# A ring of 29 probability chunks, score bursts eleven ahead of the aggregation, and q and k split by GpSimd

### What does this kernel compute?

```python
q, k, v = x @ Wq.T + bq, x @ Wk.T + bk, x @ Wv.T        # x (8, 1024, 64)
score = softmax(einsum('bnc,bmc->bnm', q, k), axis=1)   # over n
score = einsum('bnm,mc->bnc', score, adj)               # adj (1024, 1024)
y = x + einsum('bnm,bmc->bnc', score, v)
out = (y - mean(y)) / sqrt(var(y) + 1e-5)               # over the 64 channels
```

### What was edited?

`probs` becomes a ring of 29 chunks over all batches instead of three whole batches of 8; two fewer tiles elsewhere (one buffer of `x_half`, a smaller DMA scratch of 1024 and a shorter filler) make the room. Eleven score bursts instead of nine run before the first aggregation, with ten adjacency pieces of equal size between them. The aggregation's bursts have 3, 2 and 3 chunks, with the mixing of the batch before behind the 2; at the end, where no scores are left, it stands behind the first burst. ScalarE moves the projection from PSUM to `qk_raw`, and GpSimd makes the high and the low part from there; only the first batch's are made as before. There are nine warm-up matmuls instead of eight, on a constant that is there from the start and not on the zeros that VectorE writes.

```diff
...
 PROJECT_AT = 4
-WARM_UPS = 8
-HEAD = 3
+WARM_UPS = 9
+RING = 29
+KEPT = 4
 LAST = B - 1
-LATER_ADJ = ((3, 0, 24), (4, 0, 12), (4, 12, 24), (5, 0, 14), (5, 14, 24), (6, 0, 12), (6, 12, 24), (7, 0, 24))
+LATER_ADJ = tuple((group, first, first + 12) for group in range(EARLY_ADJ, NCH) for first in (0, 12))
 LAST_PARTS = (range(0, 3), range(3, 4))
...
 SCORE_BURSTS = (range(0, 2), range(2, 5), range(5, 8))
-AGG_BURSTS = (range(0, 2), range(2, 5), range(5, 8))
-FIRST_AGG_BURSTS = (range(0, 3), range(3, 6), range(6, 8))
+AGG_BURSTS = (range(0, 3), range(3, 5), range(5, 8))
+ALL_BURSTS = [(batch, i) for batch in range(B) for i in range(len(SCORE_BURSTS))]
+AHEAD = len(LATER_ADJ) + 1
 def bits(ap):
...
         w_qk_low = sb("w_qk_low", [P, P], F32R)
-        x_half = sb("x_half", [P, 2, BANK])
+        x_half = sb("x_half", [P, BANK])
         x_high = sb("x_high", [P, BANK], F32R)
...
         qk_low = sb("qk_low", [P, 2, HALVES, BANK], F32R)
+        qk_raw = sb("qk_raw", [P, HALVES, BANK])
         k_high = sb("k_high", [P, 2, BANK], F32R)
         k_low = sb("k_low", [P, 2, BANK], F32R)
...
         BURSTS = len(AGG_BURSTS)
-        def agg_bursts(b):
-            return FIRST_AGG_BURSTS if b == 0 else AGG_BURSTS
+        def mixed_at(b):
+            return 1 if AHEAD + b * BURSTS < len(ALL_BURSTS) else 0
+        def place(b, j):
+            return (b * NCH + j) % RING
         def rows(h):
             return slice(h * C, (h + 1) * C)
...
             double_k(2)
...
             double_k(3)
+            load_x(5)
             load_x_own(0)
             for b in range(LAST):
-                if b + HEAD + 2 < B:
-                    load_x(b + HEAD + 2)
+                if b + 4 < B:
+                    double_k(b + 4)
+                if b + 6 < B:
+                    load_x(b + 6)
                 load_x_own(b + 1)
-                if b + HEAD + 1 < B:
-                    double_k(b + HEAD + 1)
                 if b > 0:
...
             store(LAST - 1)
...
                     pe.wait_ge(ax_copied, 2)
                 elif j == 3 and batch + 1 < B:
-                    pe.wait_ge(qk_split, (batch + 1) * HALVES + HALVES)
+                    pe.wait_ge(qk_moved, (batch + 1) * HALVES)
                 elif j == 3:
                     pe.wait_ge(exp_done, (batch - 1) * NCH + 7)
...
                 pe.wait_ge(agg_copied, b + 1)
                 mix(range(HALF_K), acc[:, b % 2, :]).then_inc(mixed, 1)
-            pe.wait_ge(zeros_set, 1)
+            idle = nc.const_aps.tensor(0.0, [P, P], F32)
             for _ in range(WARM_UPS):
-                nc.tensor.matmul(acc[:, 0, 0:P], zeros[:, :], zeros[:, :], start=True, stop=True)
+                nc.tensor.matmul(acc[:, 0, 0:P], idle, idle, start=True, stop=True)
             early_adj_times_x()
-            for b in range(HEAD):
-                for i in range(BURSTS):
-                    score_burst(b, i)
-                    if b * BURSTS + i < len(LATER_ADJ):
-                        adj_times_x(*LATER_ADJ[b * BURSTS + i])
+            for n in range(AHEAD):
+                score_burst(*ALL_BURSTS[n])
+                if n < len(LATER_ADJ):
+                    adj_times_x(*LATER_ADJ[n])
             for b in range(LAST):
-                scored = b + HEAD <= B
-                if b > 0 and scored:
-                    mix_batch(b - 1)
                 for i in range(BURSTS):
                     aggregate(b, i)
-                    if i == 0 and not scored:
+                    if b > 0 and i == mixed_at(b):
                         mix_batch(b - 1)
-                    if b + HEAD < B:
-                        score_burst(b + HEAD, i)
+                    n = AHEAD + b * BURSTS + i
+                    if n < len(ALL_BURSTS):
+                        score_burst(*ALL_BURSTS[n])
             pe.wait_ge(last_divided, 1)
             pe.wait_ge(exp_done, B * NCH)
...
                     act.wait_ge(ax_ready, group - ADJ_BUFS + 1)
                 nc.scalar.activation(adj_high[:, n % ADJ_BUFS, :], adj_raw[:, n, :], ACT.Copy).then_inc(adj_rounded, 1)
-            def round_qk(batch, h):
+            def round_first_qk(h):
+                act.wait_ge(projected, 1)
+                nc.scalar.activation(qk_high[:, 0, h, :], projection(0)[:, h, :], ACT.Identity,
+                                     bias=bias[:, h:h + 1]).then_inc(qk_rounded, 1)
+            def move_qk(batch, h):
                 act.wait_ge(projected, batch + 1)
                 if batch > 1:
-                    act.wait_ge(scores_ready, (batch - 1) * NCH)
-                nc.scalar.activation(qk_high[:, batch % 2, h, :], projection(batch)[:, h, :], ACT.Identity,
-                                     bias=bias[:, h:h + 1]).then_inc(qk_rounded, 1)
+                    act.wait_ge(qk_split, batch * HALVES)
+                nc.scalar.activation(qk_raw[:, h, :], projection(batch)[:, h, :], ACT.Identity,
+                                     bias=bias[:, h:h + 1]).then_inc(qk_moved, 1)
             def exp(batch, j):
-                par = batch % HEAD
-                if batch >= HEAD:
-                    burst = [j in chunks for chunks in agg_bursts(batch - HEAD)].index(True)
-                    act.wait_ge(aggregated, (batch - HEAD) * BURSTS + burst + 1)
-                elif batch == HEAD - 1 and j >= EARLY_ADJ:
-                    act.wait_ge(adj_split, j - EARLY_ADJ + 1)
+                kept = batch % KEPT
+                n = batch * NCH + j
+                if n >= RING:
+                    b, chunk = divmod(n - RING, NCH)
+                    burst = [chunk in chunks for chunks in AGG_BURSTS].index(True)
+                    act.wait_ge(aggregated, b * BURSTS + burst + 1)
+                elif n >= RING - LATER:
+                    act.wait_ge(adj_split, n - (RING - LATER) + 1)
                 act.wait_ge(max_done, batch * NCH + j + 1)
-                nc.scalar.activation(probs[:, par, j, :], buffer_of(j)[:, :, :].rearrange("p h m -> p (h m)"),
-                                     ACT.Exp, bias=neg_max[:, par, j:j + 1],
-                                     accum_out=sums[:, par, j:j + 1]).then_inc(exp_done, 1)
+                nc.scalar.activation(probs[:, place(batch, j), :], buffer_of(j)[:, :, :].rearrange("p h m -> p (h m)"),
+                                     ACT.Exp, bias=neg_max[:, kept, j:j + 1],
+                                     accum_out=sums[:, kept, j:j + 1]).then_inc(exp_done, 1)
             def exps(batch, i):
...
                         for h in range(HALVES):
-                            round_qk(batch + 1, h)
+                            move_qk(batch + 1, h)
             act.wait_ge(zeros_set, 1)
             nc.scalar.activation(idle_mark[:, 0:1], zeros[:, 0:1], ACT.Exp)
...
                         if b > 0:
...
                         nc.scalar.activation(agg[:, :], acc[:, b % 2, :], ACT.Copy).then_inc(agg_copied, 1)
-                    if b + HEAD < B:
-                        exps(b + HEAD, i)
+                    n = AHEAD + b * BURSTS + i
+                    if n < len(ALL_BURSTS):
+                        exps(*ALL_BURSTS[n])
             nc.scalar.activation(idle_mark[:, 1:2], zeros[:, 0:1], ACT.Sqrt)
...
             def maximum(batch, j):
                 dve.wait_ge(scores_ready, batch * NCH + j + 1)
-                nc.vector.tensor_reduce(neg_max[:, batch % HEAD, j:j + 1],
+                nc.vector.tensor_reduce(neg_max[:, batch % KEPT, j:j + 1],
                                         buffer_of(j)[:, :, :].rearrange("p h m -> p (h m)"), AX_X, ALU.max,
                                         negate=True).then_inc(max_done, 1)
-            def maxima(batch, i):
+            def maxima(batch, i, add=None):
                 for j in SCORE_BURSTS[i]:
                     maximum(batch, j)
-                    if j == 0 and batch > HEAD:
-                        residual(batch - HEAD - 1)
-            def split_next_qk(batch):
-                if batch + 1 < B:
-                    for h in range(HALVES):
-                        split_qk(batch + 1, h)
+                    if add is not None and j == SCORE_BURSTS[i][0]:
+                        residual(add)
             def reciprocals(batch):
                 dve.wait_ge(exp_done, batch * NCH + NCH)
-                nc.vector.reciprocal(recip[:, batch % 2, :], sums[:, batch % HEAD, :]).then_inc(recip_done, 1)
+                nc.vector.reciprocal(recip[:, batch % 2, :], sums[:, batch % KEPT, :]).then_inc(recip_done, 1)
             def residual(b):
                 dve.wait_ge(mixed, b + 1)
...
             for k in range(NCH):
...
             for h in range(HALVES):
-                split_qk(0, h)
+                split_first_qk(h)
             for group in EARLY_ORDER:
                 copy_ax(group)
-            for b in range(HEAD):
-                for i in range(BURSTS):
-                    maxima(b, i)
-                    if i == 0:
-                        split_next_qk(b)
```

(137 more changed lines are left out.)

### Where does the old version spend its time?

How to read it: one execution, slowest core, us unless ns; L and a number is a source line. 1 busy time by engine, 2 the same in 40 slices (tenths; PEclk the granted TensorE clock), 3 DMA queues, 4 the chain that set the end, 5 groups by cost and what they waited for, 6 DMA issues and landing times.

```text
span 172.6 us, 3277 instructions
## 1 busy us (share of the span) xinstructions
PE 166.5 (96%) x1248; PEld 107.6 (62%) x1248; DVE 127.7 (74%) x256; ACT 105.4 (61%) x183; POOL 71.8 (42%) x66
## 2 busy tenths in 40 slices
PE   7999999999999999999999999999999999999980
PEld 7888888878787899445455654454563444343560
DVE  1359395988798884778779969988996899335543
ACT  4567407687698861886955867786586498012223
POOL 0799990633605420041040634280073046827143
PEclk9999999999999999999999999999999999999997
DMA  5999871600340142307016034303501101212111
GB/s 156 341 394 400 224 285 44 138 0 4 69 115 0 26 102 63 123 13 169 0 27 159 0 111 115 81 2 111 134 4 61 61 0 62 65 63 59 61 66 61
DMA packets 9344, 17.13 MB, mean 99 GB/s; under 512 B 1264, under 2 KB 2672, under 8 KB 9328
## 3 DMA queue, kind: packets, MB, share of 16 engines
q1 hardware_dynamic: 9184, 16.72, 32.4%
q10 hardware_dynamic: 144, 0.20, 0.3%
HBM read 10.62 MB, written 2.10 MB: 74 GB/s over the span
## 4 chain that ended last, share of the span: by engine, by line
PE 96%; DVE 2%; ACT 1%; issue 0%; DVEq 0%
PE acc L462 29%; PE scores L374 28%; PE acc L447 16%; PE scores L389 7%; PE acc L489 4%; PE acc L389 3%; PE scores L336 3%; PE acc L473 3%; PE acc L499 2%; DVE stats L776 1%; PE scores L473 1%; ACT y L636 0%; DVE y L771 0%; DVE moments L783 0%; PE scores L489 0%
## 5 line engine op out<-in xcount | busy, mean ns | idle before, releaser
L565 ACT ACTIVATE probs<-scores,neg_max 128x1024 f32<-128x1024 f32 x64 | 71.5, 1117 | 38.3 <-DVE neg_max L674 38.3
L674 DVE TENSOR_REDUCE neg_max<-scores 128x1 f32<-128x1024 f32 x64 | 75.0, 1215 | 11.3 <-PE scores L374 11.3
L462 PE MATMUL acc<-probs,ax_scaled 128*64 128x512 f32 x224 | 51.5, 597 | 0.0
L462 PEld LDWEIGHTS acc<-probs,ax_scaled 128*64 128x64 f32 x224 | 14.9, 136 | 26.2 <-issue 25.9
L846 POOL TENSOR_TENSOR ax_scaled<-ax,recip 128x512 f32<-128x512 f32 (+2 forms) x8 | 7.5, 938 | 48.2 <-DVE recip L691 38.8
L374 PE MATMUL scores<-qk_high 64*128 64x512 f32 x64 | 27.0, 422 | 0.0
L374 PE MATMUL scores<-qk_high,k_high 64*128 64x512 f32 x64 | 26.9, 421 | 0.0
L374 PE MATMUL scores<-qk_high,k_low 64*128 64x512 f32 x64 | 24.9, 389 | 0.0
L374 PE MATMUL scores<-qk_high,qk_low 64*128 64x512 f32 x64 | 24.9, 389 | 0.0
L374 PE MATMUL scores<-qk_low,k_high 64*128 64x512 f32 x64 | 24.9, 388 | 0.0
L374 PE MATMUL scores<-qk_low,qk_high 64*128 64x512 f32 x64 | 24.8, 388 | 0.0
(11 more groups left out here) (80 smaller groups left out, 256.1 us busy)
## 6 DMA issues: line engine op xcount, KB each, us to landing
adj_raw<-adjT SPq DMA_DIRECT2D x5, 512.0 KB, 6.4
x_nodes<-xn SPq DMA_DIRECT2D x8, 256.0 KB, 5.1
x_half<-xT SPq DMA_DIRECT2D x8, 256.0 KB, 3.0
k_high<-qk_high SPq DMA_DIRECT2D x16, 128.0 KB, 2.3
k_low<-qk_low SPq DMA_DIRECT2D x16, 128.0 KB, 2.4
x_own<-x_rows SPq DMA_DIRECT2D x8, 256.0 KB, 2.6
out<-normed SPq DMA_DIRECT2D x7, 256.0 KB, 2.0
early_raw<-adj_early SPq DMA_DIRECT2D x8, 192.0 KB, 4.8
```

The lines of the kernel that those rows point to most:

```text
L462: last = nc.tensor.matmul(acc[rows(h), b % 2, :], ax_scaled[:, b % 2, j, :], probs[:, b % HEAD, j, h * BANK:(h + 1) * BANK], start=(j == 0 ...
L565: nc.scalar.activation(probs[:, par, j, :], buffer_of(j)[:, :, :].rearrange("p h m -> p (h m)"), ACT.Exp, bias=neg_max[:, par, j:j + 1], a ...
L674: nc.vector.tensor_reduce(neg_max[:, batch % HEAD, j:j + 1], buffer_of(j)[:, :, :].rearrange("p h m -> p (h m)"), AX_X, ALU.max, negate=Tr ...
```

### How long did it take before?

| | before |
|---|---|
| time, median of 3 runs | 173.96 us (173.76 to 174.51) |
| time of the profiled execution | 174.51 us |
| its span | 172.6 us |
| TensorE (PE) busy | 166.5 us, 96% |
| VectorE (DVE) busy | 127.7 us, 74% |
| ScalarE (ACT) busy | 105.4 us, 61% |
| GpSimd (POOL) busy | 71.8 us, 42% |
| TensorE's granted clock, mean | 0.994 of full speed |

### What was expected?

The prediction took TensorE to bound the kernel from its first matmul to within 6 us of the end. Its terms: 173.96 - 0.5 - 0.3 - 0.3 + 0.4 = 173.3 us, range 172.4 to 174.2.

### Faster or slower?

Change in run time: +5.3%.

| | before | changed |
|---|---|---|
| time, median of 6 runs each | 174.56 us | 183.67 us |
| ratio, with its 95% interval | | 1.053 (1.050 to 1.056) |
| time of the profiled execution | 174.51 us | 182.66 us |
| its span | 172.6 us | 180.9 us |
| GpSimd busy | 71.8 us | 95.5 us |

The ratio leaves out one run of the kernel before, of 177.89 us, that was in a slower state.

The account below looks back on a forecast made before the run.

Parts of the forecast that it names:

- GpSimd splits q and k within some 3.6 us of a 15 us period: Each batch on GpSimd: copy and subtraction take some 3.6 us of about 15, and TensorE does not wait for them.
- The strongest way to a slower time: GpSimd's queue late with q and k or sums' division: TensorE waits tenths per batch, 175 us; slower by over 0.5%: 0.14.
- TensorE bounds the kernel: Whole kernel: TensorE is busy 166.5 of 172.6 us and holds 96% of the chain of waits.
- 13 score bursts instead of 15: TensorE's score bursts beside aggregation: two fewer pay about 0.25 us for switching between kinds of matmul, -0.5 us.
- a burst that a wait breaks is mended: One TensorE burst of 2.54 us where 2.29 is usual: VectorE's lighter queue may remove its wait, -0.3 us.
- the first short burst comes too soon for its buffers: First batch's two-chunk aggregation, no mixing beside it: next scores come up to 0.9 us sooner after needed exponentials, +0.4 us.
- The opening's small waits shrink: Opening of the kernel: VectorE's lighter queue may take away small waits, -0.3 us.
- The start, with nine warm-up matmuls that begin sooner: Kernel start: warm-ups begin perhaps 0.3 us earlier and end 0.2 us later, which sooner warmth may return: about 0.

### Why was the prediction wrong?

The forecast was 173.3 us; the kernel takes 183.67 us. **The main cause of the loss is the order of SyncE's DMA queue: the copies that double the keys of batches 6 and 7 stand behind the stores of batches 0 and 1, which are still waiting for their normalization.** With the keys put ahead of the store and nothing else altered, the changed kernel takes 174.29 us beside 174.27 of the kernel before. With the keys put behind the store and nothing else altered, the kernel before takes 191.98 us.

The sum of the loss, from the trace of the changed kernel's profiled execution (182.66 us): two holes on TensorE, 3.49 and 3.37 us, and the stretch at half clock behind the first: from 114.23 to 120.88 us the scores and one aggregation burst take 6.65 us, and the same work takes 5.02 us (110.62 to 115.64) with the keys ahead of the store. That is 1.63 us, and all three are 8.49 us. The span with the keys ahead of the store is 172.3 us; with the three it would be 180.8, and 180.9 was measured.

- *GpSimd splits q and k within some 3.6 us of a 15 us period, and "q and k are wanted later than that, so I expect no wait from it."* This step failed. GpSimd's time was priced about right (measured 1.04 + 2.38 = 3.4), but q and k were followed no further. Between GpSimd and TensorE lies a DMA that SyncE must issue, and SyncE works through its list in order. The diff leaves the keys of batch 6 behind the store of batch 0, as before; what it moves are their times. Before, the store left at 101.07 us, the keys' low half was issued at 107.00, and TensorE wanted batch 6 at 116.25. Now the scores run two bursts further ahead of the aggregation, so TensorE wants batch 6 at 110.7, the low half is ready at 104.02, and the store, with the mixing behind two aggregation bursts of the next batch instead of ahead of them, leaves at 109.68. A wait that cost nothing came to lie on the path. The kernel before, in SyncE's queue and then in the chain:

```profile
101.07 0.35 SPq L284 DMA_DIRECT2D out<-normed  x1
...
107.00 1.23 SPq L279 DMA_DIRECT2D k_low<-qk_low  x2
```

```profile
68.99 2.73 PE acc L462 x12
...
116.25 0.89 PE scores L374 x3
...
165.63 0.68 PE scores L489 x12
```

- *The strongest way to a slower time: GpSimd late with q and k or with the division of the sums, 175 us.* It named the wrong holder. With q and k back on VectorE and the queue's order kept the kernel takes 186.03 us; with GpSimd's work and the keys ahead of the store 174.29 us.
- *TensorE bounds the kernel; 13 score bursts instead of 15 stand among the aggregation and pay 0.25 us each for the switch between kinds of matmul (-0.5); a burst that a wait breaks is mended (-0.3); the first short burst comes too soon for its buffers (+0.4).* TensorE did not stay the bound, as it waited 6.9 us for keys. With the keys ahead of the store the terms can be read. From the first aggregation to TensorE's last matmul the kernel before takes 97.32 us (68.99 to 166.31) and that run 92.57 (73.39 to 165.96); five score chunks and a projection that now run earlier are 6 times 0.68 = 4.09 us of it (0.682 each, unrounded), and 0.66 are a gain. The forecast was 0.4. The first short burst takes 2.61 us where 2.28 and 2.30 follow in the next batches, so +0.3; how the rest divides was not isolated. Two readings behind the forecast were a little short: the broken burst took 2.57 us with the gap inside it, not 2.54, and TensorE ends 6.3 us before the end of the span, not within 6.
- *The opening's small waits shrink: -0.3 us.* Wrong in sign. From the first score to the first aggregation the changed kernel takes 50.74 us (22.77 to 73.51), the one before 46.09 (22.90 to 68.99); less the 4.09 us moved there, 0.56 us were added. Bursts of 2.04 us take 2.14 and 2.15 there at several places, and one 2.32. What holds them was not isolated.
- *The start, with nine warm-up matmuls that begin sooner: about 0.* The first scores begin 0.13 us earlier.

So the ring, the bursts and the work taken from VectorE give no measurable gain even with the order mended: 0.66 and 0.13 gained against 0.56 lost, and a ratio of 1.0007 (0.998 to 1.0033).

The Trainium skill, "Perfetto Trace Analysis", section "DMA Optimizations", says that it may make sense to give inputs (from HBM) and outputs (to HBM) to different issuing engines. Here the keys are copies within SBUF and the store goes to HBM. They share SyncE, and the changed kernel with the keys ahead of the store, 174.29 us, shows an order on the one engine without a hole; no run tried a second engine.

### What carries over to other kernels?

When two streams of work are moved against each other, go through the list of every engine that issues DMAs, and write beside each wait when it will end; one instruction that waits holds all behind it, as the store held keys that were whole for 5.7 us here (104.02 to 109.68). A queue's order that cost nothing is no evidence that it will cost nothing: here only the times moved, not the order. Order a DMA list by when each transfer is wanted, and put a store, which nobody waits for soon, behind what feeds TensorE.

### What was not expected of the hardware?

The half clock after a hole can cost about half as much again as the hole. In the profiled execution of the changed kernel it came after the first hole (1.63 us for 3.49 us idle), when TensorE had been at work again for about 1 us, and not after the second of 3.37 us. That execution has a mean granted clock of 0.989 and is the shortest of six; the other five have 0.980 or 0.981 and are 0.8 to 2.1 us longer. A second such stretch would make them so, but no trace of them shows it. With q and k on VectorE the clock fell at both holes: 0.3 us before TensorE went back to work at the one of 3.84 us, and 0.2 us after it at the one of 3.39. In the kernel before with the keys behind the store it fell at all three holes: 1.1 us before the end of the first, of 4.49 us, and some 1 us into the work behind the other two, of 3.92 us each. So the length of the idle time alone does not tell whether or when it falls. The clock's slices on the profile page of that run:

```profile
PEclk9999999999999999999999589996999699999999
```

The Trainium skill, "TensorE: Matmul & The Clock Gate", part 1, says that the gate passes either half or all of the clock. The changed kernel's windows behind the first hole agree: from 115.50 to 117.50 us the clock is 0.50, and the 0.67 from 117.50 to 119.50 is a mean over both levels, since 0.2 us windows show 0.50 up to 118.80 and 1.00 from 119.00 on.
